# Making the state-space tables V, A, B and W by units of heads, with separate memory for the halves' copies

### Which function is being tuned?

```python
# state-space kernel of 192 heads (H), 64 modes (N), 512 positions (ell)
dt = exp(log_dt); dtA = A * dt[:, None]
C = C * (exp(dtA) - 1.0) / A
V = exp(dtA[:, :, None] * ell)
K = 2.0 * einsum('chn,hnl->chl', C, V).real        # the first 192 rows of h
h = concatenate([K, txt], axis=1)                  # 320 x 512
h = h + attention(layernorm(h))
h = h + feed_forward(layernorm(h))                 # 1-bit weights, 512 -> 2048 -> 512
```

### What was edited?

The heads are cut in five units (4, 6, 8, 8 and 6 rows of 3 heads). For each unit VectorE makes A and B, sums them to W, makes the unit's columns of V, and scales W; the first three units are interleaved by kind of work, the last two go one after the other. TensorE waits for the V and the copies of the unit that it takes; the first two units share one bank of PSUM. `apart` gets memory of its own, and A and B shrink to the width of the widest unit. ScalarE and VectorE handle the phases and sines of the blocks (W) ahead of the second part of those of the steps (V).

```diff
--- before.py
+++ after.py
@@ -168,13 +168,16 @@
         fw = tables[:, 2 * NV:2 * NV + 3 * NW, :].rearrange("p (s k) h -> p s k h", s=3)
         rv, rw = tables[:, 2 * NV + 3 * NW:3 * NV + 3 * NW, :], tables[:, 3 * NV + 3 * NW:3 * NV + 4 * NW, :]
 
-        apart = tables[:, 0:4 * BLOCKS, :].rearrange("p (q t c) h -> p q t c h", q=2, t=2)
+        apart = sb("ssm_apart", [P, 2, 2, BLOCKS, TAB])
         magv, magw = sb("ssm_magv", [P, STEP, TAB]), sb("ssm_magw", [P, BLOCKS, TAB])
         V, W = sb("ssm_v", [P, 2, STEP, TAB]), sb("ssm_w", [P, 2, BLOCKS, TAB])
-        A, B = sb("ssm_a", [P, 2, NW, TAB]), sb("ssm_b", [P, 2, NW, TAB])
+        UNITS = ((0, 4), (4, 10), (10, 18), (18, 26), (26, 32))
+        BANK_OF = ((0, 1), (2,), (3,), (4,))
+        widest = GROUPS * max(r1 - r0 for r0, r1 in UNITS)
+        A, B = sb("ssm_a", [P, 2, NW, widest]), sb("ssm_b", [P, 2, NW, widest])
         KT = sb("ssm_kt", [GROUPS * STEP, 64, BLOCKS])
-        UNITS = ((0, 10), (10, 20), (20, 28), (28, 32))
-        psK = [ctx.enter_context(nc.psum_tensor(f"psK{b}", [P, HALF, 2, BLOCKS], F32)) for b in range(len(UNITS))]
+        BANK_ROWS = [(UNITS[units[0]][0], UNITS[units[-1]][1]) for units in BANK_OF]
+        psK = [ctx.enter_context(nc.psum_tensor(f"psK{b}", [P, HALF, 2, BLOCKS], F32)) for b in range(len(BANK_OF))]
         BANKS, of_bank = 4, BLOCKS // 4
         psX = [ctx.enter_context(nc.psum_tensor(f"psXK{i}", [P, of_bank, GROUPS, STEP], F32)) for i in range(BANKS)]
 
@@ -187,13 +190,15 @@
 
         own_half = consts[:, TOKEN_HALVES:TOKEN_HALVES + 2]
         BY_ACT, BY_DVE = (0, 1), (2, 3)
+
+        V_MADE_BY = (8, 8, 12, 16, 20)
         CLOCK, EARLY = 2, 24
         sine_table = sb("sine_table", [P, 1])
         block = ctx.enter_context(nc.Block())
 
         def rows_in(b):
 
-            r0, r1 = UNITS[b]
+            r0, r1 = BANK_ROWS[b]
             return KT.rearrange("p (t r) c -> p r t c", t=2)[:, r0:r1], psK[b][0:GROUPS * STEP, 0:r1 - r0]
 
         def tokens_out(b):
@@ -238,17 +243,20 @@
             act.wait_ge(s_quarter, 2)
             go(sine_table[:, :], plus, ACT.Sin)
 
-            act.wait_ge(s_turns, 1)
-            for j, c in enumerate(CHV):
+            def steps_v(c):
                 for k in range(c.start, c.stop):
                     go(fv[:, 1, k, :], turns[:, :], ACT.Copy, scale=float(k)).then_inc(s_xv, 1)
                 act.wait_ge(s_xv, c.stop)
                 go(rv[:, c, :], fv[:, 1, c, :], ACT.Copy, bias=ROUND).then_inc(s_rv, 1)
+
+            act.wait_ge(s_turns, 1)
+            steps_v(CHV[0])
             act.wait_ge(s_blocks, 1)
             for k in range(NW):
                 go(fw[:, 1, k, :], blocks[:, :], ACT.Copy, scale=float(k)).then_inc(s_xw, 1)
             act.wait_ge(s_xw, NW)
             go(rw[:, :, :], fw[:, 1], ACT.Copy, bias=ROUND).then_inc(s_rw, 1)
+            steps_v(CHV[1])
 
             act.wait_ge(s_coefph, 2)
             go(S["SH"], turns[:, :], ACT.Sin, scale=TWO_PI / 2).then_inc(s_coefsin, 1)
@@ -256,14 +264,14 @@
             go(turned[:, 2, :], S["FF"][:, 1, :], ACT.Sin, scale=-TWO_PI).then_inc(s_coefsin, 1)
             go(turned[:, 0::3, :], S["AA"], ACT.Sin, scale=-TWO_PI, bias=plus).then_inc(s_coefsin, 1)
 
-            act.wait_ge(s_av, 2)
-            go(fv[:, 0], fv[:, 0], ACT.Sin, scale=-TWO_PI, bias=plus).then_inc(s_sv, 1)
-            go(fv[:, 1], fv[:, 1], ACT.Sin, scale=-TWO_PI).then_inc(s_sv, 1)
             act.wait_ge(s_aw, 1)
             go(fw[:, 2], fw[:, 0], ACT.Sin, scale=TWO_PI, bias=minus).then_inc(s_sw, 1)
             go(fw[:, 1], fw[:, 1], ACT.Sin, scale=-TWO_PI).then_inc(s_sw, 1)
             act.wait_ge(s_sw, 1)
             go(fw[:, 0], fw[:, 0], ACT.Sin, scale=-TWO_PI, bias=plus).then_inc(s_sw, 1)
+            act.wait_ge(s_av, 2)
+            go(fv[:, 0], fv[:, 0], ACT.Sin, scale=-TWO_PI, bias=plus).then_inc(s_sv, 1)
+            go(fv[:, 1], fv[:, 1], ACT.Sin, scale=-TWO_PI).then_inc(s_sv, 1)
             magnitudes_v(range(EARLY, STEP))
             for e in range(BLOCKS):
                 c = BLOCKS // 2 + e if e < BLOCKS // 2 else BLOCKS - 1 - e
@@ -413,17 +421,21 @@
             nc.vector.tensor_tensor(S["FF"], S["TRI"], S["RR"], ALU.subtract).then_inc(s_coefph, 1)
             dve.wait_ge(s_coefph, 1)
             size(S["AA"], S["FF"], s_coefph)
-            for j, c in enumerate(CHV):
+            def wrapped_v(j):
+                c = CHV[j]
                 dve.wait_ge(s_rv, j + 1)
                 wrap(fv[:, 1, c, :], rv[:, c, :], s_wv)
                 dve.wait_ge(s_wv, j + 1)
                 size(fv[:, 0, c, :], fv[:, 1, c, :], s_av)
+
+            wrapped_v(0)
             dve.wait_ge(s_exp, 2)
             stt("EM", "E1", 1.0, "TH", ALU.add, ALU.mult)
             dve.wait_ge(s_rw, 1)
             wrap(fw[:, 1], rw[:, :, :], s_ww)
             dve.wait_ge(s_ww, 1)
             size(fw[:, 0], fw[:, 1], s_aw)
+            wrapped_v(1)
 
             dve.wait_ge(s_coefsin, 4)
             ch.wait()
@@ -439,32 +451,59 @@
             tt(S["Q"][:, 1, :], S["PQ"][:, 1, :], S["QX"][:, 0, :], ALU.add)
 
             near, far = slice(0, HALF), slice(HALF, STEP)
+            up, down = slice(0, BLOCKS // 2), slice(BLOCKS // 2, BLOCKS)
             COS, SIN = 0, 1
-            for n in (COS, SIN):
-                dve.wait_ge(s_sv, n + 1)
+            heads_of = lambda n: slice(UNITS[n][0] * GROUPS, UNITS[n][1] * GROUPS)
+            flat = lambda a: a.rearrange("p s k h -> p (s k) h")
+
+            def blocks_summed(n):
+                h = heads_of(n)
+                size_of = h.stop - h.start
+                dve.wait_ge(s_sw, 3)
+                by = lambda j: spread(S["Q"][:, j, h], 1, 2 * NW)
+                a, b = A[:, :, :, 0:size_of], B[:, :, :, 0:size_of]
+                ch.wait()
+                tt(flat(a), flat(fw[:, 0:2, :, h]), by(0), ALU.mult)
+                last = tt(flat(b), flat(fw[:, 1:3, :, h]), by(1), ALU.mult)
+                ch.wait(last)
+                tt(W[:, :, up, h], a[:, :, 0:NW - 1], b[:, :, 0:NW - 1], ALU.subtract)
+                return tt(W[:, :, down, h], a[:, :, 1:NW], b[:, :, 1:NW], ALU.add)
+
+            def steps_near(n):
+                h = heads_of(n)
+                dve.wait_ge(s_sv, 2)
                 dve.wait_ge(s_magv, HALF)
-                nc.vector.tensor_tensor(V[:, n, near, :], fv[:, n, 0:HALF, :], magv[:, near, :], ALU.mult).then_inc(s_v, 1)
-            flat = lambda a: a.rearrange("p s k h -> p (s k) h")
-            by = lambda j: spread(S["Q"][:, j], 1, 2 * NW)
-            dve.wait_ge(s_sw, 3)
-            ch.wait()
-            tt(flat(A[:, :, :, :]), flat(fw[:, 0:2]), by(0), ALU.mult)
-            products = tt(flat(B[:, :, :, :]), flat(fw[:, 1:3]), by(1), ALU.mult)
-            dve.wait_ge(s_magv, STEP)
-            nc.vector.tensor_tensor(V[:, COS, far, :], fv[:, COS, 1:NV, :], magv[:, far, :], ALU.mult).then_inc(s_v, 1)
-            nc.vector.scalar_tensor_tensor(out=V[:, SIN, far, :], in0=fv[:, SIN, 1:NV, :], scalar=-1.0, in1=magv[:, far, :], op0=ALU.mult, op1=ALU.mult).then_inc(s_v, 1)
-
-            up, down = slice(0, BLOCKS // 2), slice(BLOCKS // 2, BLOCKS)
-            ch.wait(products)
-            for r0, r1 in UNITS:
-                h = slice(r0 * GROUPS, r1 * GROUPS)
-                tt(W[:, :, up, h], A[:, :, 0:NW - 1, h], B[:, :, 0:NW - 1, h], ALU.subtract)
-                last = tt(W[:, :, down, h], A[:, :, 1:NW, h], B[:, :, 1:NW, h], ALU.add)
+                for part in (COS, SIN):
+                    nc.vector.tensor_tensor(V[:, part, near, h], fv[:, part, 0:HALF, h], magv[:, near, h], ALU.mult).then_inc(s_v, 1)
+
+            def steps_far(n):
+                h = heads_of(n)
+                dve.wait_ge(s_magv, STEP)
+                nc.vector.tensor_tensor(V[:, COS, far, h], fv[:, COS, 1:NV, h], magv[:, far, h], ALU.mult).then_inc(s_v, 1)
+                nc.vector.scalar_tensor_tensor(out=V[:, SIN, far, h], in0=fv[:, SIN, 1:NV, h], scalar=-1.0, in1=magv[:, far, h], op0=ALU.mult, op1=ALU.mult).then_inc(s_v, 1)
+
+            def blocks_scaled(n, summed):
+                h = heads_of(n)
                 dve.wait_ge(s_magw, BLOCKS)
-                ch.wait(last)
+                ch.wait(summed)
                 nc.vector.scalar_tensor_tensor(out=W[:, SIN, up, h], in0=W[:, SIN, up, h], scalar=-1.0, in1=magw[:, up, h], op0=ALU.mult, op1=ALU.mult).then_inc(s_w, 1)
                 nc.vector.tensor_tensor(W[:, COS, :, h], W[:, COS, :, h], magw[:, :, h], ALU.mult).then_inc(s_w, 1)
                 nc.vector.tensor_tensor(W[:, SIN, down, h], W[:, SIN, down, h], magw[:, down, h], ALU.mult).then_inc(s_w, 1)
+
+            summed = [blocks_summed(n) for n in (0, 1, 2)]
+            for n in (0, 1):
+                steps_near(n)
+            for n in (0, 1):
+                steps_far(n)
+            steps_near(2)
+            steps_far(2)
+            for n in (0, 1, 2):
+                blocks_scaled(n, summed[n])
```

(25 more changed lines are left out.)

### What does the profiler show before the change?

The page is one execution under the profiler, slowest core; times in us unless marked ns, Lnnn a source line. Parts: engine busy times, 40 slices in busy tenths (PEclk is TensorE's granted clock), DMA queues, the critical chain, the costliest instruction groups (busy, mean ns, idle before and its releaser), DMA issues. The chain is left out here.

```text
span 180.3 us, 3291 instructions; the slowest of 8 cores (173.5 to 180.3 us)
## 1 busy us (share of the span) xinstructions
PE 127.7 (71%) x1180; PEld 76.1 (42%) x1180; DVE 120.9 (67%) x272; ACT 118.0 (65%) x261; POOL 45.5 (25%) x141
## 2 busy tenths in 40 slices
PE   0000000099856999539899998989998999999991
PEld 0000000099854567524455553434343354445570
DVE  2999999991175475418995597682528859988411
ACT  4999995394042869529664798666972847995430
POOL 1000000000005000001155154252300657997700
PEclk9999999999999988865888888888888888888888
DMA  5999992000009994739133333149600000000102
GB/s 101 258 327 316 229 218 64 0 4 4 4 10 249 290 333 161 158 79 217 12 119 121 116 123 117 21 140 324 160 4 0 0 0 0 0 2 0 62 0 87
DMA packets 7743, 19.97 MB, mean 111 GB/s; under 512 B 880, under 2 KB 3888, under 8 KB 7248
## 3 DMA queue, kind: packets, MB, share of 16 engines
q1 hardware_dynamic: 6576, 15.58, 32.5%
q10 hardware_dynamic: 1152, 4.19, 7.5%
HBM read 18.25 MB, written 1.47 MB: 109 GB/s over the span
## 5 line engine op out<-in xcount | busy, mean ns | idle before, releaser
L490 PE MATMUL psK<-ssm_phases,ssm_v 128*32 128x32 f32 x384 | 11.8, 283 | 36.5 <-ACT ssm_phases L277 36.5
L991 DVE TENSOR_REDUCE mx<-psP 128x2 f32<-128x512 f32 (+2 forms) x40 | 23.1, 604 | 13.4 <-PE psP L818 8.2
L490 PEld LDWEIGHTS psK<-ssm_phases,ssm_v 128*32 128x32 f32 x384 | 11.7, 195 | 36.5 <-issue 36.5
L958 ACT ACTIVATE prob<-psS 128x512 f32<-128x512 f32 x32 | 18.7, 604 | 9.3 <-PE psS L845 9.0
L1109 ACT ACTIVATE w_signs<-w_stage 128x1024 bf16<-128x1024 f32 x16 | 16.9, 1054 | 7.5 <-PEq L561 4.3
L1068 POOL TENSOR_SCALAR_AFFINE_SELECT prob<-prob 128x256 f32<-128x256 f32 x32 | 12.9, 407 | 19.8 <-ACT prob L958 19.1
L1115 ACT ACTIVATE w_stage<-w_stage 128x1024 f32<-128x1024 f32 x16 | 16.9, 1059 | 0.3
L716 PE MATMUL psP<-sb_wo,att 128*128 128x512 f32 (+1 forms) x32 | 14.1, 712 | 0.0
L635 POOL MEMSET ln_power<- 128x3 f32 x1 | 0.1, 100 | 51.7 <-POOLq L146 51.7
L277 ACT ACTIVATE ssm_phases<-ssm_w,consts 128x960 f32<-128x960 f32 (+2 forms) x8 | 7.3, 1000 | 5.2 <-DVE ssm_w L467 5.2
L869 PE MATMUL psW<-prob,heads_v 128*32 128x192 f32 (+1 forms) x128 | 10.1, 441 | 0.8 <-POOL prob L1068 0.8
(11 more groups left out here) (211 smaller groups left out, 321.9 us busy)
## 6 DMA issues: line engine op xcount, KB each, us to landing
w_stage<-in_w SPq DMA_DIRECT2D x8, 512.0 KB, 9.6
w_stage<-in_w ACTq DMA_DIRECT2D x8, 512.0 KB, 3.8
heads_q<-in_padding SPq DMA_DIRECT2D x1, 1920.0 KB, 21.8
sb_wq<-in_wq SPq DMA_DIRECT2D x1, 1024.0 KB, 9.1
sb_wo<-in_wo SPq DMA_DIRECT2D x1, 1024.0 KB, 15.0
b_rows<-in_b SPq DMA_DIRECT2D x1, 1024.0 KB, 6.6
rope<-in_rope SPq DMA_DIRECT2D x1, 640.0 KB, 6.6
q_rows<-rope_parts SPq DMA_DIRECT2D x4, 160.0 KB, 3.6
```

What stands on the lines that cost most here:

```text
L490: mm = nc.tensor.matmul(psK[b][j * STEP:(j + 1) * STEP, row - r0], V[:, part, :, h], apart[:, part, :, :, h], start=(part == 0), stop=(par ...
L958: nc.scalar.activation(prob[:, (g // 2) % 2, i % (2 * GQ), :], o[:, :], ACT.Exp, scale=DK ** -0.5).then_inc(s_exp, 1)
L991: done(nc.vector.tensor_reduce(to, of, AX.X, ALU.max, negate=True), n)
```

### What were the times without the change?

| | us |
|---|---|
| time, median of 3 runs | 181.36 (181.24 to 181.9) |
| the profiled execution's own time | 181.75 |
| its span, slowest core | 180.3 |
| PE / DVE / ACT / POOL busy in the span | 127.7 / 120.9 / 118.0 / 45.5 |
| stretch of the state-space stage | 0 to about 52.9 |

### What was expected?

VectorE was taken to set the pace. TensorE starts 3.8 us earlier, loses 1.8 us in gaps, ends about 2.1 us earlier; the last copy out grows 0.1 us, so 2.0 us off gives 179.4 us, range 178.5 to 181.0.

### What happened to the run time?

Change in run time: -0.58%.

| | before | after |
|---|---|---|
| time, median of 12 runs | 181.70 us (180.97 to 182.36) | 180.69 us (180.12 to 181.51) |
| span, slowest core, of the profiled execution | 180.3 us | 179.8 us |
| DVE instructions in the span, busy | 272, 120.9 us | 301, 123.3 us |

The ratio is 0.9942, with a 95% interval of 0.9918 to 0.9966: the changed kernel is faster by about 1.0 us. The forecast was 2.0 us, taken off a median of 181.36 us that three executions of the kernel before had given.

What follows compares the result with a forecast made beforehand.

Steps and rivals of the forecast that it cites:

- two gaps: TensorE's waits after units 0 to 2 and after unit 3, for the next unit's copies: 1.8 us lost.
- The early start: TensorE's first product, once three units have V, A and B: from 32.7 us instead of 36.51, 3.8 us earlier.
- the price of VectorE's work while TensorE runs: VectorE's later units: 1.02 ns an element, 0.07 us an instruction plus waits; W of unit 3 at 38.3, unit 4 at 42.4.
- the last 72 products: TensorE's products after unit 4's copies at 43.9 us: 2.2 us, ending at 46.2.
- A smaller term that cancelled: VectorE before TensorE's first product: three A/B/W units 5.1 us, V 4.5, first scaling 0.6; copies 1.2 us after W.
- The strongest way to the other side: VectorE's short runs of heads: 0.1 us more on each of 55 instructions, 182.6 us; chance of slower 0.07.
- All behind the stage shifts along: Everything after TensorE's products, from the next block on, moves earlier with the 2.0 us taken off the path.

### Why was the prediction right in its direction and wrong in its size?

The prediction said: VectorE sets the pace, TensorE starts 3.8 us earlier, loses 1.8 us in two gaps, ends 2.1 us earlier, and 2.0 us come off the time, to 179.4 us. Measured: 180.69 us against 181.70 for the kernel before, 1.0 us less, ratio 0.9942 (0.9918 to 0.9966). Below, "after the turns" counts from the moment at which the phases per step begin to be written, which every version does alike; units are counted from 0.

**Main cause of the gain: the small first unit.** Before, ten rows of heads had to be summed, scaled and copied twice before TensorE's first product; now it is four. With only the five units put into the kernel before (and the order of its tables changed, which alone moved the next block's start by 0.06 us, within the spread of the cores), that block opened 42.10 us after the turns instead of 43.17. That is 1.07 us of the 1.22 us that the whole change brings, and the kernel took 0.9951 (0.9924 to 0.9978) of its time before. The separate memory of the copies is worth about another 0.15 us: with the copies put back, the whole change opens the next block at 42.09 instead of 41.95. The tables V, A and B by units, the bulk of the edit, bring nothing: 42.09 with them, 42.10 without.

**The early start: right, and mostly worthless.** TensorE did start 3.4 us earlier (33.7 us in the profiled execution; 32.7 was forecast, and 0.6 us of the difference is only that this core's work began later in its span). The gaps came where they were said to come, behind units 2 and 3, 1.16 and 0.73 us. But the prediction took "earlier start minus gaps" as a reckoning of what the early start earns. With V made for all heads at once TensorE started 2.25 us later than in the changed kernel and ended in the same place, 37.22 against 37.21 us after the turns. TensorE's end is the later of two: its start plus 11.6 us of products, or the last unit's copies (behind VectorE's last W) plus that unit's products. In the changed kernel it was the second.

**The step that failed: the price of VectorE's work while TensorE runs.** The prediction took 1.02 ns an element and 0.07 us an instruction for all units. In total these fit as long as TensorE is idle: with TensorE held back until all tables were there, VectorE's work from the first A to the last W took 21.28 us, where the prediction had 21.2 (21.2 to 42.4). In the changed kernel it took 21.82. On the slowest core a V product of 384 elements took 641 to 656 ns beside TensorE's products instead of 549. TensorE took up the last unit 34.91 us after the turns; with TensorE held back its copies were there at 34.31, and the prediction's sum gives 34.27 (44.0 less 9.73, at which the turns stand in the trace of before). So 0.6 us of the missing 0.8 us is the slowing by the overlap, 0.54 of it on VectorE. ScalarE's copies of 768 elements were slowed too (1,054 instead of 936 ns on average), but the last unit's copies, which TensorE waits for, hardly were (1.46 us together, against 1.44 with TensorE held). Another 0.1 us is the last 72 products, 2.3 us where 2.2 were reckoned from the mean of the long run.

**A smaller term that cancelled.** Up to TensorE's first product the sum was 0.37 us too short (22.97 forecast, 23.34 us after the turns measured), since the A, B and W of three units took 5.4 us and not 5.1. Without TensorE's interference the later units made that up, as the 34.31 against 34.27 shows; that part of the agreement is luck.

**The strongest way to the other side** was that short runs of heads would make every instruction 0.1 us dearer, as the W sum of 192 elements had taken 483 ns and a product of as many 386 ns. It was wrong, and its two rows could not have shown it: both instructions ran over the same 12 columns. With TensorE idle, in the changed kernel, the sum took 356 ns and the product 348 ns:

```profile
L304 DVE TENSOR_TENSOR ssm_w<-ssm_a,ssm_b 128x192 f32<-128x192 f32 x2 | 0.6, 356 | 0.0
...
L490 DVE TENSOR_TENSOR ssm_w<-ssm_w,ssm_magw 128x192 f32<-128x192 f32 x1 | 0.3, 348 | 0.0
```

The 483 and 386 ns were both read while TensorE ran; the interference was visible before the prediction was made and was put down to the shape. The price of this rival was also reckoned too low: 0.1 us on 55 instructions is 5.5 us behind a last W at 42.4, which with 1.5 us of copies and 2.2 us of products ends TensorE at about 51.6 us, 3.3 us later than before, and not just past 49.

**All behind the stage shifts along: right.** The stage gave 1.22 us, the time 1.0 us with an interval of about 0.6 to 1.5 us.

On the mechanism, the Trainium skill's page "SBUF — State Buffer" says, in the section "SBUF: two separate sides", that on the engines' side only the port pair shared by VectorE and GpSimd causes contention, and that "PE, ACT, and DVE's dedicated pair never wait on anyone". The runs here disagree: GpSimd is idle in the stretch, and VectorE's fp32 products with two SBUF inputs go from 552 to 641 ns and more when TensorE runs beside them. The measurement decides. The Trainium skill's page "VectorE: DVE Perf Modes", section "The TRN2 errata", gives (N + 151) / 0.96 ns for an fp32 tensor-tensor add, which makes an estimate of 557 ns for 384 elements; the trace agrees within 2% with its 549 ns for a product while TensorE is idle, and not while it runs. Through what TensorE's products slow VectorE (its reads of the V columns, those of the copies, or something else) was not tried and stays open.

### What carries over to other kernels?

When a producer works without a gap and a consumer is waiting, make the first unit small and stop there: the consumer's end is the later of its start plus all its work and the last unit's hand-over plus that unit's work, and an earlier start that only opens gaps is worth nothing. How small the first unit should be was not tried beyond the step from ten rows to four. Finer tables cost instructions and put more of the producer's work beside the consumer, where it may run slower. Price such work from rows taken while the same engines were running together, and when one shape looks dear, look at what else ran at that time before blaming the shape.

### What did the runs show of the hardware that was not expected?

- TensorE's fp32 products (128x32 weights, columns 96 elements apart) slow VectorE's fp32 tensor-tensor instructions that run beside them: from 549 to 641 and 656 ns for 384 elements on the slowest core (592 to 650 ns for the pair on line 477 over all cores), back to 552 ns with TensorE held. The slowing is uneven: scaling W of unit 4 took 0.30, 0.45 and 0.30 us with TensorE running, as it had for unit 1 without it. ScalarE's copies of 768 elements took 936 ns on average with TensorE held and 1,054 ns in the changed kernel. The granted clock was 1.00 and GpSimd idle in both.
- An fp32 instruction of VectorE over runs of 12 elements costs the same as one over a contiguous range, TensorE idle in both: V of 192 elements in 16 runs of 12 took 349 ns, and a subtraction of 192 contiguous elements (line 413 of the kernel before) took 350 ns. The first line is from the changed kernel's groups from 21.7 to 34 us, the second from those of the kernel before from 7 to 21 us:

```profile
L477 DVE TENSOR_TENSOR ssm_v<-ssm_phases,ssm_magv 128x192 f32<-128x192 f32 x2 | 0.6, 349 | 0.0
```

```profile
L413 DVE TENSOR_TENSOR ssm_pairs<-ssm_pairs 128x192 f32<-128x192 f32 x1 | 0.3, 350 | 0.0
```
